# Four convolution blocks in one kernel: the last stage's planes and pixels copied from SBUF, its first features made among the transposes, and its output tiles stored by SP

**Profiler page.** How to read it: one execution, slowest core, us unless ns; L and a number is a source line. 1 busy time by engine, 2 the same in 40 slices (tenths; PEclk the granted TensorE clock), 3 DMA queues, 4 the chain that set the end, 5 groups by cost and what they waited for, 6 DMA issues and landing times. The chain is left out here.

```text
span 3235.4 us, 45634 instructions
## 1 busy us (share of the span) xinstructions
PE 2720.3 (84%) x12765; PEld 2109.0 (65%) x12765; DVE 2654.6 (82%) x3536; ACT 1812.1 (56%) x2343; POOL 1831.5 (57%) x1296
## 2 busy tenths in 40 slices
PE   0087698899989779799989779799998977979998
PEld 0036587677757558577765668577774855857776
DVE  8986888788886888788888698788888488868887
ACT  7743655666643655566655355565654264556664
POOL 2013172699951355299990337189993135539998
PEclk9998899999999889899999889899999788989999
DMA  6732002988860100789881200488883010078984
GB/s 252 253 108 72 1 0 53 236 220 221 189 183 14 59 0 0 197 218 229 207 214 40 72 1 0 124 210 218 222 204 125 21 52 0 0 201 219 224 212 111
DMA packets 116198, 419.21 MB, mean 130 GB/s; under 512 B 16565, under 2 KB 30693, under 8 KB 105354
## 3 DMA queue, kind: packets, MB, share of 16 engines
q1 hardware_dynamic: 96058, 374.65, 44.9%
q10 hardware_dynamic: 18432, 38.54, 3.4%
q0 software_dynamic: 1616, 4.90, 0.5%
HBM read 340.57 MB, written 75.26 MB: 129 GB/s over the span
## 5 line engine op out<-in xcount | busy, mean ns | idle before, releaser
L927 POOL TENSOR_TENSOR work<-work 128x512 f32<-128x512 f32 x960 | 1283.7, 1342 | 405.1 <-DVE work L1353 304.5
L575 PE MATMUL psum<-workr,w 128*128 128x512 f32 (+1 forms) x5760 | 1368.7, 398 | 67.2 <-ACT workr L799 50.6
L575 PEld LDWEIGHTS psum<-workr,w 128*128 128x128 f32 (+1 forms) x5760 | 1087.6, 190 | 347.6 <-issue 51.6
L1344 DVE SCALAR_TENSOR_TENSOR work<-psum,work 128x512 f32<-128x512 f32 x1152 | 737.8, 678 | 36.4 <-POOL work L927 21.5
L544 PE MATMUL psum<-workr 128*128 128x512 f32 x2304 | 551.5, 402 | 21.4 <-DVE workr L1239 21.4
L901 POOL TENSOR_TENSOR work<-img 128x520 f32 (+1 forms) x256 | 387.5, 1543 | 282.1 <-DVE workr L1211 252.6
L544 PEld LDWEIGHTS psum<-workr 128*128 128x128 f32 x2304 | 440.0, 191 | 134.4 <-issue 24.7
L891 POOL TENSOR_TENSOR work<-work 128x1024 f32<-128x1024 f32 x40 | 112.9, 2854 | 445.1 <-DVE work L1124 439.3
L779 ACT CAST workr<-psum 128x650 fp32r<-128x650 f32 x128 | 90.0, 703 | 421.0 <-DVE psum L1320 397.9
L440 PE MATMUL psum<-work,taps 128*128 x1152 | 260.0, 389 | 44.6 <-DVE work L1075 44.6
L1317 DVE TENSOR_TENSOR psum<-psum,work 128x650 f32<-128x650 f32 x128 | 107.9, 843 | 210.0 <-ACT psum L772 209.8
(11 more groups left out here) (193 smaller groups left out, 3544.9 us busy)
## 6 DMA issues: line engine op xcount, KB each, us to landing
work<-gn_dram SPq DMA_DIRECT2D x256, 585.0 KB, 10.7
work<-gn_dram SPq DMA_DIRECT2D x256, 146.2 KB, 3.8
work<-gn_dram SPq DMA_DIRECT2D x128, 292.5 KB, 4.8
work<-in_x SPq DMA_DIRECT2D x16, 2048.0 KB, 7.2
img<-in_x SPq DMA_DIRECT2D x32, 1024.0 KB, 11.5
work<-in_mixw SPq DMA_DIRECT2D x64, 512.0 KB, 5.1
out_x<-work ACTq DMA_DIRECT2D x120, 256.0 KB, 6.3
gn_dram<-img SPq DMA_DIRECT2D x24, 1040.0 KB, 16.7
```

The costliest lines, as they stand in the source:

```text
L575: mm = T.matmul(bank(m % 6), w5[wt][0:kr, P * n:P * n + P], ft[0:kr], start=(i == 0), stop=(i == 4))
L927: G.tensor_tensor(acc_t[v], acc_t[v], pd_t[(9 * v + n) % 6], ALU.add).then_inc(s_acc, 1)
L1344: V.scalar_tensor_tensor(out=tile4(pd_t[m % 6]), in0=tile4(psum[:, m % 6, :]), scalar=0.0, in1=rv[:, q, y0:y0 + RT, x0:x0 + WO], op0=ALU.m ...
```

**Old kernel.**

| | us |
|---|---|
| median of 3 runs (lowest, highest) | 3225.7 (3224.58, 3241.78) |
| the profiled execution | 3237.26 |
| its span, first to last instruction | 3235.4 |
| PE, DVE, ACT, POOL busy in the span | 2720.3, 2654.6, 1812.1, 1831.5 |

**Task.**

```python
def _L3_conv_ref(x, conv_w, bn_gamma, bn_beta, bn_mean, bn_var):   # K = 3, S = 2, NEW = 2, C = 32
    patches = _unfold(x, oh, ow)                       # (B, C, 3, 3, 128, 128): stride 2, padded
    x1 = patches.max(axis=1).reshape(B, K * K, oh, ow)
    x2 = patches.max(axis=2).reshape(B, C * K, oh, ow)
    x3 = patches.max(axis=3).reshape(B, C * K, oh, ow)
    feat = jnp.concatenate([x1, x2, x3], axis=1)
    y = jnp.einsum('bihw,oi->bohw', feat, conv_w)      # 201 inputs, 1152 outputs
    ...                                                # batch norm
    y = jax.nn.relu(y)
    out = jnp.mean(px * w, axis=2)                     # 9 products with shifted pixels, summed
    ...
x = x + _L3_conv_ref(_gn(x), ...)
```

**Change tried.** Seven edits, all in the last stage:

- `gn_dram`, `store_rows` and `s_gnd` go. Planes and pixels are copied from `img` in SBUF to the tiles in SBUF, planes by six DMAs as before, pixels by 16 DMAs of 32 partitions where there were four with a 4-piece source.
- Loads wait for `s_gn3` (the normalised chunk) where they waited for the chunk's landing in DRAM.
- SP issues the output stores, in `load_next(i)`: both tiles of pair i-1 between the planes for pair i+2 and the maxima and pixels for pair i+1. ACT's `store` goes.
- Behind the loop SP stores pair 14's two tiles before it goes on to the next batch's image.
- The features of tile 0 are made earlier: ACT's `prepare(0)` stands ahead of the maxima's parts, and DVE's three front steps stand behind the transposed tiles 20, 21 and 24 (`FIRST`). `prepare(1)` follows the maxima's write, and both `restore` calls follow that.
- The transposed maxima move from PSUM bank 0 to bank 5, and PE's product 5 of the first tile waits until they have been read.
- DVE's loop over the transposed tiles is written out.

```diff
+FIRST = (20, 21, 24)
...
-        mxq = psum[:, 0, :].rearrange("p (m2 m1 w) -> p m1 m2 w", m2=2, m1=2)
+        mxq = psum[:, 5, :].rearrange("p (m2 m1 w) -> p m1 m2 w", m2=2, m1=2)
...
-                    sp.dma_start(a_t[k][0:32, :], gn_dram[0:32, n9]).then_inc(s_ab3[k], 16)
+                    sp.dma_start(a_t[k][0:32, :], img[0:32, n9]).then_inc(s_ab3[k], 16)
...
                 def load_pixels(u8, k):
-                    for n in range(4):
-                        sp.dma_start(r_t[k][32 * n:32 * n + 32, :].rearrange("p (q n) -> p q n", q=4),
-                                     byq[:, :, ds(u8 * PW, 9 * PW)]).then_inc(s_inr[k], 16)
-
-                def store_rows(e):
-
-                    hold(sp, s_gn3, b * NCH + (e + 1))
-                    r0 = 0 if e == 0 else 1 + CR * e
-                    r1 = HO + 2 if e == NCH - 1 else 1 + CR * (e + 1)
-                    sp.dma_start(gn_dram[:, r0 * PW:r1 * PW], img[:, r0 * PW:r1 * PW]).then_inc(s_gnd[e], 16)
+                    for q in range(4):
+                        for n in range(4):
+                            sp.dma_start(r_t[k][32 * n:32 * n + 32, 9 * PW * q:9 * PW * (q + 1)],
+                                         img[32 * q:32 * q + 32, ds(u8 * PW, 9 * PW)]).then_inc(s_inr[k], 16)
+
+                def store(n):
+
+                    hold(sp, s_acc, b * NADDS + (n // 2 * ADDS + pool_adds(n % 2, 8) + 8))
+                    sp.dma_start(out[b, :, TILE * n:TILE * n + TILE], acc_t[n % 4]).then_inc(s_out[n % 4], 16)
...
                     if i < NPAIR - 2:
                         if i % 2 == 0:
-                            hold(sp, s_gnd[i // 2 + 1], b * 16 + 16)
+                            hold(sp, s_gn3, b * NCH + (i // 2 + 2))
                         hold(sp, s_fmax, b * NT + (2 * i + 2))
                         load_planes(RP * (i + 2), p)
+                    if i:
+                        store(2 * i - 2)
+                        store(2 * i - 1)
                     hold(sp, s_pd, b * (9 * NT) + (18 * i + 18))
                     load_maxima(sp, RP * (i + 1), (p + 1) % 2)
                     load_pixels(RP * (i + 1), (p + 1) % 2)
...
-                    if i % 2 == 1 and i // 2 + 3 < NCH:
-                        store_rows(i // 2 + 3)
+                store(NT - 4)
+                store(NT - 3)
...
                 for n in range(6):
+                    if n == 5:
+                        pe.wait_ge(s_mxz, b * 4 + 4)
+                        pe.wait_ge(s_mxl, b * 2 + 2)
                     product(n, n, terms, range(4))
...
+                prepare(0)
                 act.wait_ge(s_mxp, b * (NT + 1) + (NT + 1))
...
+                prepare(1)
                 for k in range(2):
-                    shifted(0, 0, k)
-                    high(0, 0, k, free=False)
-                    side_high(0, 0, k)
                     restore(0, k)
-                    side_low(0, 0, k)
...
-                    store(j, 2 * p)
...
-                    store(j, 2 * p + 1)
...
-                with v.Fori(0, NT // 4) as j:
-                    for k in range(4):
...
+                for n in range(NT):
+                    v.wait_ge(s_mxp, b * (NT + 1) + (n + 1))
...
+                    if n in FIRST:
+                        front(0, 0, 0, FIRST.index(n))
```

More of the change, by code:

```diff
@@ L109, in build @@
         SMALL_BANK = 6
-        gn_dram = nc.dram_tensor("gn_dram", (P, IMG_N), F32, kind="Internal").ap()
         bn_dram = nc.dram_tensor("bn_dram", (2, 9 * P), F32, kind="Internal").ap()
@@ L250, in build @@
         s_gn3 = sem("s_gn3")
-        s_gnd = [sem(f"s_gnd{e}") for e in range(NCH)]
         s_mxp, s_mxr, s_mxz, s_mxd = sem("s_mxp"), sem("s_mxr"), sem("s_mxz"), sem("s_mxd")
@@ L350, in _ @@
                     load_weights(c)
-                byq = gn_dram.rearrange("(q c) n -> c q n", q=4)
                 def load_planes(u8, k):
                     n9 = ds(u8 * PW, 9 * PW)
-                    sp.dma_start(a_t[k][0:32, :], gn_dram[0:32, n9]).then_inc(s_ab3[k], 16)
[L358 to L362, removed]
@@ new lines, in load_planes @@
+                    sp.dma_start(b_t[k][0:32, PW:10 * PW], img[32:64, n9]).then_inc(s_ab3[k], 16)
+                    sp.dma_start(a_t[k][64:128, :], img[0:64, n9]).then_inc(s_ab3[k], 16)
+                    sp.dma_start(a_t[k][32:64, :], img[64:96, n9]).then_inc(s_ab3[k], 16)
+                    sp.dma_start(b_t[k][32:64, PW:10 * PW], img[96:128, n9]).then_inc(s_ab3[k], 16)
+                    sp.dma_start(b_t[k][64:128, PW:10 * PW], img[64:128, n9]).then_inc(s_ab3[k], 16)
+                def load_pixels(u8, k):
+                    for q in range(4):
+                        for n in range(4):
+                            sp.dma_start(r_t[k][32 * n:32 * n + 32, 9 * PW * q:9 * PW * (q + 1)],
+                                         img[32 * q:32 * q + 32, ds(u8 * PW, 9 * PW)]).then_inc(s_inr[k], 16)
@@ L386, in load_next @@
                     load_pixels(RP * (i + 1), (p + 1) % 2)
-                store_rows(0)
-                hold(sp, s_gnd[0], b * 16 + 16)
+                hold(sp, s_gn3, b * NCH + 1)
                 load_planes(0, 0)
@@ L392, in _ @@
                 load_planes(RP, 1)
-                store_rows(1)
-                store_rows(2)
                 hold(sp, s_ones, b * 2 + 2)
@@ L399, in _ @@
                     load_next(i)
-                    if i % 2 == 1 and i // 2 + 3 < NCH:
-                        store_rows(i // 2 + 3)
+                store(NT - 4)
+                store(NT - 3)
+                for p in range(2):
+                    hold(sp, s_ab3[p], b * (96 * (NPAIR // 2)) + 96 * (NPAIR // 2))
+                    hold(sp, s_inr[p], b * (256 * (NPAIR // 2)) + 256 * (NPAIR // 2))
             for k in range(4):
@@ L558, in _ @@
                 for q in range(4):
-                    mm = T.transpose(bank(0)[:, P * q:P * q + P], mxt[:, P * q:P * q + P], cs("ident"))
+                    mm = T.transpose(bank(5)[:, P * q:P * q + P], mxt[:, P * q:P * q + P], cs("ident"))
                 mm.then_inc(s_mxp, 1)
@@ L754, in _ @@
                                  ).then_inc(s_gn3, 1)
[L755 to L764, removed]
                 def shifted(j, p, k):
@@ L805, in restore, with prepare @@
                                  ACT.Identity, bias=mom[:, 0:1], scale=std).then_inc(s_res, 1)
[L807 to L813, removed]
+                def prepare(k):
                     shifted(0, 0, k)
@@ L816, in _ @@
                     side_high(0, 0, k)
+                    side_low(0, 0, k)
+                act.wait_ge(s_tail, b * 32 + 16)
+                act.wait_ge(s_guard, b * 3 + 3)
+                prepare(0)
+                act.wait_ge(s_mxp, b * (NT + 1) + (NT + 1))
+                for v in (0, 2):
+                    A.copy(mzq[:, v, :, 1:3, :], mxq).then_inc(s_mxz, 1)
+                    A.copy(mzq[:, v, :, 0, 1:WO], mxq[:, :, 1, 0:WO - 1]).then_inc(s_mxz, 1)
+                act.wait_ge(s_mxz, b * 4 + 4)
+                act.wait_ge(s_mxl, b * 2 + 2)
+                act.wait_ge(s_guard, b * 3 + 3)
+                act.dma_start(mx_dram[0:HO, MXI:MXR], mz.bitcast(F32)).then_inc(s_mxd, 16)
+                act.dma_start(mx_dram[1:HO + 1, 0:MXI], mz[:, MXI:2 * MXI].bitcast(F32)).then_inc(s_mxd, 16)
+                prepare(1)
+                for k in range(2):
                     restore(0, k)
-                    side_low(0, 0, k)
                 def step(j, p, more=True):
@@ L1323, in front @@
                         V.tensor_tensor(gl[k], fps, gh[k].bitcast(F32), ALU.subtract).then_inc(s_gl, 1)
+                for n in range(NT):
+                    v.wait_ge(s_mxp, b * (NT + 1) + (n + 1))
+                    V.tensor_reduce(mx_rq[:, RT * n:RT * n + RT, :],
+                                    psum[:, 2 + n % 4, :].rearrange("p (r q c) -> p r q c", r=RT, q=4), AX.X, ALU.max
+                                    ).then_inc(s_mxr, 1)
+                    if n in FIRST:
+                        front(0, 0, 0, FIRST.index(n))
                 def pair(j, p, more=True, first=False):
                     rv = r_t[p].rearrange("p (q r w) -> p q r w", q=4, w=PW)
-                    v.wait_ge(s_inr[p], b * (32 * NPAIR) + j * 64 + 64)
+                    v.wait_ge(s_inr[p], b * (128 * NPAIR) + j * 256 + 256)
                     for m in range(18):
@@ L1366, in _ @@
                                 ALU.subtract).then_inc(s_mxl, 1)
-                for k in range(2):
-                    for step in range(3):
-                        front(0, 0, k, step)
+                for step in range(3):
+                    front(0, 0, 1, step)
                 pair(0, 0, first=True)
```

**After the run.** Run time went down by 1.3%.

The changed kernel takes 3189.0 us (median of 4 runs, 3185.21 to 3200.57) where the kernel before, in 4 runs with the earlier three among them, takes 3229.9 (3224.58 to 3241.78): a ratio of 0.987, 95% interval 0.9843 to 0.9896. That is faster by 1.3%, some 41 us. The forecast was 3179 and 47 us less, its range 3160 to 3213. The profiled execution went from 3237.3 to 3189.8 us.

What follows compares the result with a forecast made beforehand. The prediction took a ring of waits through POOL, ACT's store, DVE and PE, 21.62 us a pair, as the bound. Gains of 8.3 + 3.4 = 11.7 us a batch, 47 over four, take 3225.7 to 3179 us; range 3160 to 3213.

Steps and rivals of the forecast that it cites:

- The ring: Last stage: waits through POOL, ACT's store and copies, DVE, PE and back set 21.62 us a pair; moving stores opens it.
- What is late next, 21.1 us: Last stage's pair period once stores leave ACT: 21.1 us (20.92 to 21.4), saving 8.3 us a batch (3.5 to 11.2).
- PE's 21.0: Last stage: PE's 90 matmuls a pair need 20.9 to 21.2 us, taken as 21.0.
- POOL's 20.92 "alone": Last stage: POOL's 15 adds a pair take 20.92 us without its wait, the low end for the new period.
- The start, 3.4 us a batch: Start of the last stage: early tile 0 features bring POOL's first add from +46.6 to +43.2, 3.4 us earlier (0 to 6).
- the maxima chain: Start of the stage: maxima's write at +30.6, landing +37, loaded +39.5; PE waits for this, which is late next, not features.
- Sources in SBUF cost nothing: Planes and pixels from SBUF: 4.23 MB a pair at 209 to 243 GB/s take 17.4 to 20.2 us, hidden; cost nothing.
- SP's queue: SP's 16 pixel issues at 0.432 us take 6.9 us, SP busy about 11 of 21 us; slack some 3 us, cost nothing.
- Into the next batch: Next image's loads wait for pair 14's stores on SP; hidden, zero cost with an upper end of 2 us a batch.
- the sum of 47 us: Whole kernel: 8.3 steady plus 3.4 at the start makes 11.7 us a batch, 47 us over four batches.

Runs made afterwards that it cites:

- the one-input kernel: The changed kernel with DVE's three adds of two slots a pair replaced by a reduction with a single SBUF input, output incomplete; ratio to the kernel before 0.9809.
- the four-add kernel: The changed kernel with products 3 and 4 of a pair's first tile also added on DVE, leaving POOL 14 adds a pair; 3167.1 us, ratio 0.9813.

**Why the prediction was right, step by step.**

**The ring.** Right, and shown from both sides: putting the stores back on ACT restores each of its waits and 21.61 us, moving them alone to the kernel before gives 21.33. The chain of waits in one pair was enough to find it, though POOL, PE and the ring lay within 0.7 us of one another.

**What is late next, 21.1 us.** The mis-sized term. The period was to be 21.1 us and is 21.35, which makes 3.5 us a batch out of 8.3, at the very end of the range given for it. PE's 21.0 was right: it is what the one-input kernel (21.02) and the four-add kernel (20.96 to 21.00) run at. Wrong was POOL's 20.92 "alone". That figure had been read in a state in which POOL waited 0.71 us for L1349, so this add of DVE ran for all but its first 0.2 us while POOL stood still, and delayed no add of POOL's. Once POOL doesn't wait, it runs beside the third DVE add too, and one more of its adds is lengthened. In the timeline of the changed kernel's DVE:

```profile
722.39 1.28 DVE L1357 TENSOR_TENSOR work<-work 128x512 f32<-128x512 f32 x1
...
726.86 1.16 DVE L1353 TENSOR_TENSOR work<-work 128x512 f32<-128x512 f32 x1
```

POOL's add that begins at 727.54, while L1353 is running, takes 1.62 us, and its neighbours 1.29 and 1.30, as its line of that stretch has it:

```profile
L929 POOL TENSOR_TENSOR work<-work x3: 1290/1297/1616, 724.9 to 727.5; 128x512 f32<-128x512 f32 x3
```

Three such adds in 15 instead of two are 0.33 us a pair: 20.92 becomes 21.25, and to it comes the ordinary gap ahead of a pair's first add, some 0.1 us, in place of the wait. That is the measured 21.35. The one-input kernel, which differs in DVE's adds alone, loses the long adds and falls to 20.20 us for 15. The Trainium skill, page "SBUF — State Buffer", section "Who interferes with whom", has the rule: a VectorE instruction with two SBUF inputs contends with a GpSimd instruction that reads SBUF. The trace agrees, with 0.33 us for each meeting. Had I counted DVE's adds against POOL's instead of taking POOL's measured stretch, the term would have been right.

**The start, 3.4 us a batch.** Right in kind, and it gave more, 5.6 on average (5.0, 6.7, 6.3 and 4.4). Half of the miss is the baseline: the sum was made on batch 0, whose first add was at +46.6, while the other three stood at +47.8 to +48.3. The other half is the maxima chain, whose second write went out at +30.2 (30.6 forecast), whose load was issued at +35.6 (37) and for which PE waited until +38.1 (39.5). That this chain, not the features, is late next was right: PE's 5.38 us of idleness name it.

**Sources in SBUF cost nothing.** Right, in the steady part. They also give little: 4.9 us by the medians, 8.7 in the last stage over four batches by the profiles, and all of it at the start of the stage. The Trainium skill, page "SBUF — State Buffer", section "Summary: rules for kernel authors", has its rule of 128 partitions and one DMA for a DMA-bound transfer. It did not decide here, since DMA wasn't the bound, at a share of 0.83. With eight more copies a pair DVE does wait for them.

**SP's queue.** Its slack was overestimated, without consequence. SP's timeline:

```profile
715.90 10.68 SPq L365 DMA_DIRECT2D work<-img  x16
```

The 16 issues take 10.68 us, not 6.9. The median of 0.432 had been read from copies out of DRAM. In the kernel with DRAM sources and the same 16 issues it nearly holds:

```profile
715.65 7.37 SPq L367 DMA_DIRECT2D work<-gn_dram  x16
```

So the source is what made an issue dearer, 0.67 us instead of 0.46, not their number. SP is busy for most of the pair. The pixels still land in time, as no wait of DVE for a DMA shows from 700 to 860 us.

**Into the next batch.** Right: ACT's first read of the next image comes 0.4 us after DVE's last product, as before, though the loads are issued 25 us later, counted from that product.

The two misses have opposite signs, 4.8 too much and 2.2 too little a batch, and 11.7 predicted stands against 9.1 measured within the stage. That the sum of 47 us meets the 47.4 between the two profiled executions is luck: the stage gave 36.5 of them.

**What to carry to other kernels.**

Look for the instruction that closes a ring without a data dependence: an engine that must wait before it issues someone else's store. Move it to a queue whose waits nobody's compute stands behind. When a wait is to vanish, don't take the other engine's rate from a trace in which it still waited: ask which instructions ran only in that wait, and what they do when they run beside it. Before an instruction is moved out of one engine's way, look at what stands behind it in the order of the engine that waits for it. Once the ring is open, moving one add a tile pair from the new bound (POOL) to the engine with room (DVE) was worth half as much as the whole change.

**What the runs showed that I had not expected.**

**One group of matmuls takes 32.8 or 49.1 us.** The kernel before, in the window of the DFT along the width (L477, 256 matmuls) of batch 2 and of batch 3:

```profile
1777.00:1827.00 50.00, 29.28 (x256) 28.97 (x256) 0.92 0.33 108
2537.00:2587.00 50.00, 43.78 (x256) 43.36 (x256) 0.66 0.08 24
```

The clock granted in the second is 0.66 on average where it is 0.92 in the first. Most of the second group ran at 1.2 GHz (0.50 from 2545 to 2569 us), all of the first at 2.4 (1.00 from 1777.6 to 1810.4). From its first to its last matmul it takes 49.1 us instead of 32.8, 16.3 more, which is the 16 us of the table above. The changed kernel's profile has 32.8 in all four batches, the four-add kernel's has one of 49.1, the one-input kernel's three. Runs of one kernel differ in steps of about that size (3165.6, 3165.6, 3167.1, 3181.9, 3181.9 for four adds), so a change of less than 0.5% in such a kernel should be read stage by stage in the profile and not from medians of few runs. What decides between the two was not tried.

**The two engines take turns.** DVE's add of two SBUF operands, 0.68 us alone, takes 1.28 us when it begins at 722.39 in the middle of a POOL add that ends at 723.12, so it ends 0.55 us after it; the one at 726.86 likewise ends 0.55 after the POOL add's end at 727.47. The POOL add that follows each begins while DVE's is still running and is 0.33 us longer:

```profile
723.20 1.64 POOL L929 TENSOR_TENSOR work<-work 128x512 f32<-128x512 f32 x1
```

It ends 1.17 us after DVE's end at 723.67. Both are nearly the time alone (0.68 and 1.30) less 0.13. Read this way, neither slows for its whole length; after its first 0.13 us each waits for the other's end. The whole trace of the changed kernel bears it out. All 187 POOL adds that begin during a DVE add of two SBUF operands take 1.59 us or more and end 1.13 to 1.17 us after it. Of the 294 that begin during one of DVE's front steps, which have one operand in SBUF and one in PSUM, none takes more than 1.31.
